# Scores by seven products: P1 copied into the third sum's bank, E stored by ScalarE, C21 masked from its bank

### Which function is being tuned?

```python
output = jnp.einsum('bni,io->bno', feature, weight)
q = jnp.einsum('bni,io->bno', feature, wq)
k = jnp.einsum('bni,io->bno', feature, wk)
alpha = jnp.einsum('bno,bmo->bnm', q, k)
alpha = jnp.maximum(alpha, 0.0) * (graph != 0).astype(alpha.dtype)
alpha = jax.nn.softmax(alpha, axis=1)
r = jnp.einsum('bnm,bmo->bno', alpha, output)
return _layernorm(x + r)
```

### Which lines change?

ScalarE copies P1 from sum1's bank into sum3's bank, and TensorE accumulates P6, P7 and P4 onto it. So sum3 holds E after P6, which ScalarE stores to C12's place, and C21 after P4, which VectorE's mask reads from the bank. The additions P1 + P6, P1 + P5 (GpSimd) and P1 + sum3 are gone, and C22 is sum3 + P5. The lower tile is masked in two halves. P1 no longer lies in the buffer of x's rows, whose loads are issued after the graph loads of group 1.

```diff
@@ sync
                     sp.dma_start(graph[:, slot, :], adj_t[tile(slot * PAIRS + i), :]).then_inc(graph_loaded[slot], DMA)
-            sp.wait_ge(c21_done, PAIRS)
-            for n in range(XS):
-                sp.dma_start(rows[:, n, :], x[tile(n), :]).then_inc(rows_loaded[n], DMA)
+                if i == 1:
+                    for n in range(XS):
+                        sp.dma_start(rows[:, n, :], x[tile(n), :]).then_inc(rows_loaded[n], DMA)
@@ tensor, group(i)
                 block_product(sum2, T1, False, p5_done)
-                if i == 0:
-                    pe.wait_ge(q_stored, KT + 1)
-                elif i >= 2:
-                    pe.wait_ge(c21_done, i - 1)
-                block_product(sum3, T2, False, p6_done)
-                pe.wait_ge(p1_stored, i + 1)
+                pe.wait_ge(p1_copied, i + 1)
+                block_product(sum3, T2, True, p6_done)
                 block_product(sum1, R21, True, c11_done)
-                pe.wait_ge(p1_p6_done, i + 1)
+                pe.wait_ge(e_stored, i + 1)
                 block_product(sum3, T3, True, p67_done)
@@ scalar
-            def store_p1(i):
+            def copy_p1(i):
+                if i == 0:
+                    act.wait_ge(q_stored, KT + 1)
+                    act.wait_ge(t_summed, t_count(T1, 0))
+                elif i == 1:
+                    act.wait_ge(b_split, 7 * KH)
+                else:
+                    act.wait_ge(c21_masked, i - 1)
                 act.wait_ge(p1_done, i + 1)
-                nc.scalar.copy(p1[i], group_ps[i][0]).then_inc(p1_stored, 1)
+                nc.scalar.copy(group_ps[i][2], group_ps[i][0]).then_inc(p1_copied, 1)
+            def store_e(i):
...
+                act.wait_ge(p6_done, i + 1)
+                nc.scalar.copy(c_place(i, 0, 1), group_ps[i][2]).then_inc(e_stored, 1)
...
             store_v(3)
-            store_p1(0)
+            copy_p1(0)
             split_b(T4, 1)
             store_p5(0)
+            store_e(0)
             for i in range(1, PAIRS):
-                store_p1(i)
+                copy_p1(i)
                 store_p5(i)
+                store_e(i)
                 softmax(2 * i - 2)
                 softmax(2 * i - 1)
@@ vector
-            def form_p1_p6(g):
...
             def form_c22(g):
                 dve.wait_ge(p67_done, g + 1)
-                dve.wait_ge(p1_p5_done, g + 1)
+                dve.wait_ge(p5_stored, g + 1)
-            def form_c21(g):
...
-            form_p1_p6(0)
             split_b(T4, 1)
...
-                if i > 0:
-                    form_p1_p6(i)
...
-                form_c21(i)
+                dve.wait_ge(p674_done, i + 1)
+                dve.wait_ge(graph_loaded[1], DMA * (i + 1))
+                mask(lower, half(0), group_ps[i][2], c21_masked)
                 clip(2 * i, upper_masked)
                 if i > 0:
                     invert(2 * i - 1)
-                dve.wait_ge(c21_done, i + 1)
-                dve.wait_ge(graph_loaded[1], DMA * (i + 1))
-                mask(lower, slice(0, N), probs[:, lower, :], lower_masked)
+                dve.wait_ge(c22_done, i + 1)
+                mask(lower, half(1), probs[:, lower, half(1)], lower_masked)
@@ gpsimd
-            for i in range(PAIRS):
-                nc.gpsimd.tensor_tensor(place, p1[i], place, ALU.add).then_inc(p1_p5_done, 1)
```

More of the change, by code:

```diff
@@ L87, in graph_attention_layernorm @@
         v_raw = sb("v_raw", [P, EARLY, D], F32)
-        p1 = [rows[:, i % 2, :] for i in range(PAIRS)]
         least = sb("least", [P, MT], F32)
@@ L149, in graph_attention_layernorm @@
         p674_done = sem("p674_done")
-        p1_stored = sem("p1_stored")
+        p1_copied = sem("p1_copied")
         p5_stored = sem("p5_stored")
-        p1_p5_done = sem("p1_p5_done")
-        p1_p6_done = sem("p1_p6_done")
+        e_stored = sem("e_stored")
         c11_masked = sem("c11_masked")
@@ L156, in graph_attention_layernorm @@
         c12_done = sem("c12_done")
-        c21_done = sem("c21_done")
+        c21_masked = sem("c21_masked")
         upper_masked = sem("upper_masked")
@@ L509, in store_q @@
                 nc.scalar.copy(q_raw(h, e), q_ps[h][e]).then_inc(q_stored, 1)
-            def store_p1(i):
+            def copy_p1(i):
                 if i == 0:
[L514 to L518, removed]
-                act.wait_ge(p1_done, i + 1)
-                nc.scalar.copy(p1[i], group_ps[i][0]).then_inc(p1_stored, 1)
+                    act.wait_ge(q_stored, KT + 1)
[4 more added lines that the diff above has]
+                    act.wait_ge(c21_masked, i - 1)
+                act.wait_ge(p1_done, i + 1)
+                nc.scalar.copy(group_ps[i][2], group_ps[i][0]).then_inc(p1_copied, 1)
+            def store_e(i):
+                if i == 0:
+                    act.wait_ge(b_split, b_lo_order.index((T1, 1)) + 1)
+                    act.wait_ge(t_summed, t_count(T2, 1))
+                elif i == 1:
+                    act.wait_ge(b_split, 7 * KH)
+                act.wait_ge(p6_done, i + 1)
+                nc.scalar.copy(c_place(i, 0, 1), group_ps[i][2]).then_inc(e_stored, 1)
             def store_p5(i):
@@ L731, in split_b @@
                                         ALU.subtract).then_inc(b_split, 1)
-            def form_p1_p6(g):
-                dve.wait_ge(p6_done, g + 1)
-                dve.wait_ge(p1_stored, g + 1)
-                nc.vector.tensor_tensor(c_place(g, 0, 1), group_ps[g][2], p1[g], ALU.add).then_inc(p1_p6_done, 1)
             def form_c22(g):
                 dve.wait_ge(p67_done, g + 1)
-                dve.wait_ge(p1_p5_done, g + 1)
+                dve.wait_ge(p5_stored, g + 1)
                 place = c_place(g, 1, 1)
@@ L748, in form_c12 @@
                 dve.wait_ge(p53_done, g + 1)
-                dve.wait_ge(p1_p6_done, g + 1)
+                dve.wait_ge(e_stored, g + 1)
                 place = c_place(g, 0, 1)
                 nc.vector.tensor_tensor(place, group_ps[g][1], place, ALU.add).then_inc(c12_done, 1)
-            def form_c21(g):
-                dve.wait_ge(p674_done, g + 1)
-                nc.vector.tensor_tensor(c_place(g, 1, 0), group_ps[g][2], p1[g], ALU.add).then_inc(c21_done, 1)
             def split_v(m):
@@ L951, in _ @@
             pool.wait_ge(constants, 2)
-            for i in range(PAIRS):
-                pool.wait_ge(p1_stored, i + 1)
-                pool.wait_ge(p5_stored, i + 1)
-                place = c_place(i, 1, 1)
-                nc.gpsimd.tensor_tensor(place, p1[i], place, ALU.add).then_inc(p1_p5_done, 1)
             for n in range(MT - 1):
```

### What did one profiled run look like?

The page is one execution under the profiler, slowest core; times in us unless marked ns, Lnnn a source line. Parts: engine busy times, 40 slices in busy tenths (PEclk is TensorE's granted clock), DMA queues, the critical chain, the costliest instruction groups (busy, mean ns, idle before and its releaser), DMA issues.

```text
span 153.1 us, 2169 instructions; the slowest of 8 cores (150.1 to 153.1 us)
## 1 busy us (share of the span) xinstructions
PE 146.4 (96%) x652; PEld 121.3 (79%) x652; DVE 98.2 (64%) x160; ACT 60.5 (40%) x100; POOL 19.1 (12%) x42
## 2 busy tenths in 40 slices
PE   6999999999999999999999999999999999999960
PEld 6988888888888887888888888888888888888840
DVE  0475779999156996967779779864246347428432
ACT  3155765896235371251632536931302210212001
POOL 2000000000000003030300300000031431440721
PEclk9998888999999999999999999888899999999999
DMA  4899980052000000440624408300002232321021
GB/s 130 171 282 273 280 238 2 2 178 96 4 0 0 0 0 0 135 146 0 173 101 133 141 4 215 59 0 2 0 0 74 101 105 75 131 71 68 36 101 68
DMA packets 6587, 13.77 MB, mean 90 GB/s; under 512 B 688, under 2 KB 1200, under 8 KB 6576
## 3 DMA queue, kind: packets, MB, share of 16 engines
q1 hardware_dynamic: 6432, 13.50, 29.6%
q10 hardware_dynamic: 144, 0.13, 0.3%
HBM read 11.53 MB, written 2.10 MB: 89 GB/s over the span
## 4 chain that ended last, share of the span: by engine, by line
PE 96%; DVE 1%; issue 0%; ACT 0%; POOL 0%; DVEq 0%; ACTq 0%; POOLq 0%
PE ps L283 28%; PE ps L284 28%; PE ps L285 28%; PE ps L300 3%; PE ps L334 2%; PE ps L310 2%; PE ps L307 2%; PE ps L348 1%; PE ps L353 1%; PE ps L341 1%; DVE stats L803 0%; DVE xt_raw L929 0%; ACT xt_raw L651 0%; POOL filler_bits L943 0%; PE ps L463 0%
## 5 line engine op out<-in xcount | busy, mean ns | idle before, releaser
L284 PE MATMUL ps<-b_lo,b_hi 128*128 128x512 f32 x64 | 25.5, 398 | 0.0
L283 PE MATMUL ps<-b_hi 128*128 128x512 f32 x64 | 25.5, 398 | 0.0
L285 PE MATMUL ps<-b_hi,b_lo 128*128 128x512 f32 x64 | 25.5, 398 | 0.0
L769 DVE TENSOR_TENSOR b_lo<-probs,b_hi 128x1024 fp32r<-128x1024 f32 x8 | 9.8, 1225 | 16.1 <-ACT b_hi L557 16.1
L557 ACT CAST b_hi<-probs 128x1024 fp32r<-128x1024 f32 x8 | 8.4, 1051 | 22.6 <-PE ps L285 22.6
L958 POOL TENSOR_TENSOR probs<-xt_raw,probs 128x512 f32<-128x512 f32 x4 | 5.2, 1302 | 78.9 <-ACT probs L530 78.9
L283 PEld LDWEIGHTS ps<-b_hi 128*128 128x128 f32 x64 | 12.4, 194 | 2.6
L285 PEld LDWEIGHTS ps<-b_hi,b_lo 128*128 128x128 f32 x64 | 12.4, 194 | 2.6
L284 PEld LDWEIGHTS ps<-b_lo,b_hi 128*128 128x128 f32 x64 | 12.4, 194 | 2.6
L284 PE MATMUL ps<-xt_lo,a_hi 128*128 128x512 f32 x32 | 13.0, 407 | 0.0
L285 PE MATMUL ps<-xt_hi,a_lo 128*128 128x512 f32 x32 | 13.0, 407 | 0.0
(11 more groups left out here) (97 smaller groups left out, 259.9 us busy)
## 6 DMA issues: line engine op xcount, KB each, us to landing
xt_raw<-adj_t SPq DMA_DIRECT2D x8, 512.0 KB, 3.4
xt_raw<-x_t SPq DMA_DIRECT2D x8, 256.0 KB, 10.6
xt_raw<-x SPq DMA_DIRECT2D x8, 256.0 KB, 2.8
out<-xt_raw SPq DMA_DIRECT2D x8, 256.0 KB, 2.1
probs<-wk_t SPq DMA_DIRECT2D x4, 256.0 KB, 5.9
probs<-w SPq DMA_DIRECT2D x1, 1024.0 KB, 12.6
probs<-wq_t SPq DMA_DIRECT2D x2, 256.0 KB, 7.2
probs<-wq_t SPq DMA_DIRECT2D x3, 128.0 KB, 5.9
```

Source lines behind the costliest of these rows:

```text
L283: pe.matmul(dst, left[0], right[0], start=first, stop=False, skip_group_check=onto)
L284: pe.matmul(dst, left[0], right[1], start=False, stop=False, skip_group_check=onto)
L285: return pe.matmul(dst, left[1], right[0], start=False, stop=last, skip_group_check=onto)
L769: nc.vector.tensor_tensor(p_lo[:, n % 2, :, :], probs[:, :, tile(n)], p_hi[:, n % 2, :, :].bitcast(F32), ALU.subtract).then_inc(p_split, 1)
```

### What were the times without the change?

| | us |
|---|---|
| time, median of 3 (lowest 153.11) | 153.21 |
| the profiled execution: its own time | 154.44 |
| the profiled execution: span of the slowest core | 153.1 |
| PE busy (TensorE matmuls) | 146.4 (96%) |
| DVE busy (VectorE) | 98.2 (64%) |
| ACT busy (ScalarE) | 60.5 (40%) |
| POOL busy (GpSimd) | 19.1 (12%) |
| share of the last chain on PE | 96% |
| the only wait the PE view lists: the warm-up, L300 | 1.5 |
| one softmax pass (L541), mean of 8 | 1.15 |

### What was predicted before the run?

The prediction took TensorE to bound the kernel where the change acts. It summed 153.2 us, 1.0 us for group 0 and 0.2 us for groups 1 to 3 to 154.4 us, range 153.3 to 155.6 us.

### What happened to the run time?

Run time went up by 0.54%.

| | before | after |
|---|---|---|
| time, median of 5 (us) | 153.21 | 153.81 |
| lowest of 5 (us) | 152.84 | 153.50 |
| ratio, 95% interval | | 1.0054 (1.0039 to 1.0068) |
| profiled execution: own time, span (us) | 154.44, 153.1 | 153.50, 151.9 |

The kernel became slower by 0.4 to 0.7%, which is 0.6 to 1.04 us (0.0039 and 0.0068 of 153.21). Two executions of the kernel before, one at 295 us and the profiled one, were disturbed, as were some of those behind the experiments (near 170 us): the ratios leave such executions out, the medians count all that were timed, and the two profiled spans are not compared.

What follows compares the result with a forecast made beforehand.

Steps and rivals of the forecast that it cites:

- Nothing is to be gained, as TensorE is the bound and loses no matmul: Whole kernel: eight VectorE and four GpSimd additions go, a ScalarE copy per group comes, all off TensorE's chain; no gain.
- Groups 1 to 3 keep their pace, narrowly, at a price of 0.2 us, as a softmax pass delays VectorE: Groups 1 to 3: TensorE's waits met; the first softmax pass delays C11's mask and C22, 0.2 us for three groups together.
- In group 0 the copy is late by 1.0 us: Group 0: ScalarE, still splitting B, copies P1 from 55.02 to 55.61 us; P6 starts at 55.95, 1.0 us late.
- The row that gave 0.34 us: Group 1, 79.34 to 79.68 us: from a VectorE result to its matmul, taken also as the delay from P1's copy to P6.
- E's store waits behind P5's, which costs the same 1.0 us, not another: Group 0: E stored at 58.41 us, after P5's store; P7 at 58.75 instead of 57.72, the same 1.0 us.
- A copy into a PSUM bank could take twice as long: All four groups: ScalarE's copy takes twice its 0.59 us, so P6 waits 0.4 us more in each.
- the way to slower: Strongest way to over 2% slower: slow PSUM copy, and C22 late by 0.5 us in three groups; slower had chance 0.06.
- The 157.5 us of this case: Whole kernel's time if P6 waits 0.4 us more in four groups and C22 is 0.5 us late in three.
- The sum, 154.4 us: Whole kernel: 153.2 + 1.0 for group 0 + 0.2 for groups 1 to 3; within 2% had chance 0.92.
- the term for the later groups: Groups 1 to 3 together: 0.2 us, for the softmax pass delaying C11's mask and C22.
- That nothing later gives time back: After group 0: nothing later has slack to give back the 1.0 us lost there.

### Why was the prediction nearly right, and which term was too large?

The main cause of the 0.5% loss is one wait in group 0, the first of the four groups of the scores: TensorE's product P6 needs P1 in the third sum's bank, and ScalarE, still splitting B's operands and storing a tile of V, copies it 1.2 us after its last matmul is drawn to end (53.72 to 54.96 us). P6 starts 0.98 us late. With that copy and E's store moved ahead in ScalarE's order, in group 0 alone, the changed kernel took 151.11 us against 150.97 for the kernel before on the same chip, ratio 1.000 (0.999 to 1.0011). The wait alone, added to the kernel before, cost 0.9% (0.7 to 1.1%).

- *Nothing is to be gained, as TensorE is the bound and loses no matmul.* Right for the time. VectorE fell by 4.3 us of busy time and GpSimd by 5.2 us, and with the wait gone the kernel took the same time as before. In the scores the trace of that kernel is 0.1 to 0.2 us shorter, which the time does not show.
- *Groups 1 to 3 keep their pace, narrowly, at a price of 0.2 us, as a softmax pass delays VectorE.* The pace was right and the price is the step that failed. The stretch from the first matmul of group 1 to the end of the scores took 28.74 us before and 28.68 after. The softmax pass did hold VectorE up for 1.97 us, as feared, but in the third group C11's mask was done at 89.00 us and C22's addition started at 89.12, 0.18 us after the end of P7, which it needs in any case. The delay stayed inside this slack, so its price was zero.
- *In group 0 the copy is late by 1.0 us.* Right: 0.98 us, from the old store's place in ScalarE's order and 0.34 us between a result and its matmul. That hand-over came out at 0.35 us (copy's end at 55.55, matmul at 55.90), partly by luck. The row that gave 0.34 us was a matmul that kept the pace, 0.23 us behind the one at 79.45, so it showed that 0.34 us was enough and not that it was needed. The Trainium skill, Perfetto Trace Analysis, section "Per-instruction lifecycle: what the profiler-reported window actually captures", says that the spreading of a semaphore's update lies outside the profiled window of either instruction; the trace agrees: between the copy's end at 55.55 and the weight load of P6 at 55.87, 0.32 us belong to no row of either engine.
- *E's store waits behind P5's, which costs the same 1.0 us, not another.* Right in that no second loss came. The forecast had E stored at 58.41 us and so P7 at 58.75; E was stored at 58.25, and P7 started at 58.73 because it kept the pace behind the late P6, so the near agreement is partly chance. That E's store is late in its own right shows when P1's copy alone is moved ahead: the wait went to P7, lost 1.41 us, and the kernel took 152.31 us, 0.9% more than before.
- *A copy into a PSUM bank could take twice as long* (the way to slower). It did not: mean 574 ns over four copies, against 588 ns for E's stores of the same shape to SBUF. The 157.5 us of this case put 0.4 us on every group; group 0, which has nothing to spare, would have lost the full 0.59. The Trainium skill, PSUM — Partial Sum Buffer, section "Specifications (TRN2)", calls ScalarE's writes faster to PSUM than to SBUF; the trace agrees in sign, by 14 ns.
- *The sum, 154.4 us.* Measured 153.81: the range held it, and the sum was 0.6 us high. 0.2 us of that is the term for the later groups. The rest lies between what the traces lost, 0.98 us at P6 and 0.9 us over the scores on every core, and the 0.60 us between the medians. The interval of the ratio, 0.6 to 1.04 us, holds them all, and the same kernel with x's rows loaded late lost 0.84 us on another chip. That nothing later gives time back was right to within 0.1 us: the later groups were 0.06 us shorter, and a gain of about 0.2 us behind the last matmul was lost again in the part of an execution's time that lies outside the span of the slowest core.

The two rows behind the comparison of the copies, ScalarE's groups by line in the changed kernel (busy us, mean ns, idle before):

```profile
L528 ACT COPY probs<-ps 128x512 f32<-128x512 f32 x4 | 2.4, 588 | 2.3 <-PE ps L283 2.3
...
L517 ACT COPY ps<-ps 128x512 f32<-128x512 f32 x4 | 2.3, 574 | 14.2 <-PE ps L283 14.2
```

The rows behind the hand-over: before the change, the matmul ahead of the one that gave 0.34 us (start, duration):

```profile
79.45 0.40 PE L285 MATMUL ps<-b_hi,s_lo 128*128 128x512 f32 x1
```

and after it the weight load of P6 (PEld is TensorE's load of weights):

```profile
55.87 0.19 PEld L281 LDWEIGHTS ps<-b_hi,s_hi 128*128 128x128 f32 x1 [1.22 <-issue]
```

### What carries over to other kernels?

Where one engine is hardly ever idle, a change that relieves the others has little to gain and can lose: read each new wait against the producer's place in its own engine's order, and do so for the first pass of a loop by itself, since there the producer still has the work of the stage before (here the copy started 1.2 us after its input was there), while in the steady pass read here the copy ended 0.54 us ahead of its matmul. Moving one late producer forward can push another back: look at the next wait on the same engine before trusting the first. And price a delay on another engine at zero until its end passes what the bound engine would have waited for in any case.

### What did the runs show of the hardware that was not expected?

A matmul drawn 0.39 us long in the rows hides part of a stall: the idle time named ahead of P6 was 0.83 us, while the start times, 1.21 us apart at a pace of 0.23, give 0.98 us. With P1's copy alone moved ahead, the wait at P7 shows the same, 1.25 us named and 1.41 lost, so the idle time understates what each of these waits cost TensorE by about 0.15 us.

The span of the slowest core is not the whole of an execution's time, and a change can move the rest. The kernels that load x's rows early took 1.50 to 1.61 us more than that span, those that load them late 1.22 to 1.36 us more, in every execution whose spans are known. With P1's copy and E's store moved ahead, the slowest core's span was 149.0 to 149.6 us against 149.5 to 149.8 before, a gain that the times, 151.11 and 150.97 us, do not have.
